# Spreading the scan's step-size products over pieces four to six of a gated feed-forward, and its softplus to piece seven

**Profiler page.** The page is one execution under the profiler, slowest core; times in us unless marked ns, Lnnn a source line. Parts: engine busy times, 40 slices in busy tenths (PEclk is TensorE's granted clock), DMA queues, the critical chain, the costliest instruction groups (busy, mean ns, idle before and its releaser), DMA issues.

```text
span 674.1 us, 8180 instructions; the slowest of 8 cores (669.1 to 674.1 us)
## 1 busy us (share of the span) xinstructions
PE 590.0 (88%) x2634; PEld 440.1 (65%) x2634; DVE 493.7 (73%) x771; ACT 395.2 (59%) x708; POOL 381.3 (57%) x352
## 2 busy tenths in 40 slices
PE   1878899899999899895779979999999999999765
PEld 0666664677787677674567757677676868776422
DVE  2587569616989899846787877878787888885474
ACT  4476647478356545233768655767676676766324
POOL 2135563154826554025579997787979697665200
PEclk9998999997999798896798979999999999999969
DMA  8715362165717974303513434342514442217000
GB/s 248 237 59 147 111 177 74 33 199 171 202 53 216 260 184 143 116 0 69 150 32 71 106 71 106 54 107 49 99 45 75 101 55 70 56 33 257 1 0 32
DMA packets 32681, 71.91 MB, mean 107 GB/s; under 512 B 5584, under 2 KB 10960, under 8 KB 32000
## 3 DMA queue, kind: packets, MB, share of 16 engines
q1 hardware_dynamic: 32640, 71.40, 40.3%
HBM read 60.97 MB, written 4.92 MB: 98 GB/s over the span
## 4 chain that ended last, share of the span: by engine, by line
PE 33%; DVE 11%; issue 4%; ACT 3%; POOL 2%; DVEq 0%; ACTq 0%
PE pair_o L2235 7%; PE pair_o L2218 5%; PE pair_t L2269 3%; DVE scan_state L2082 3%; PE pair_g L111 2%; PE pair_g L113 2%; PE pair_g L112 2%; PE pair_s L111 2%; PE pair_s L113 2%; PE pair_s L112 2%; PE pair_s L2205 2%; PE pair_s L2206 2%; DVE X L2077 1%; DVE pair_nmax L2064 1%; DVE pair_qr_swapped L2042 1%
## 5 line engine op out<-in xcount | busy, mean ns | idle before, releaser
L2082 DVE TENSOR_TENSOR_SCAN scan_state<-scan_da,scan_state 128x512 f32<-128x512 f32 x64 | 101.3, 1583 | 5.9 <-POOL scan_state L1860 5.2
L1860 POOL TENSOR_TENSOR scan_state<-scan_u,scan_rows_b 128x512 f32<-128x512 f32 x64 | 99.1, 1550 | 0.8 <-DMA scan_rows_c<-bc_dram 0.8
L1874 POOL TENSOR_TENSOR scan_state<-scan_state,scan_rows_c 128x256 f32<-128x256 f32 x64 | 53.5, 836 | 49.3 <-DVE scan_state L2082 49.3
L2064 DVE TENSOR_REDUCE pair_nmax<-pair_s 128x1 f32<-128x512 f32 x64 | 43.8, 684 | 36.8 <-PE pair_s L2206 36.8
L2235 PE MATMUL pair_o<-pair_pt,pair_v 128*128 128x256 f32 x256 | 62.6, 389 | 6.4 <-DVE X L2077 6.4
L1876 POOL TENSOR_TENSOR scan_y<-scan_y,scan_state 128x256 f32<-128x256 f32 x64 | 58.1, 908 | 5.0
L2235 PEld LDWEIGHTS pair_o<-pair_pt,pair_v 128*128 128x128 f32 x256 | 48.9, 194 | 16.4 <-issue 9.1
L111 PE MATMUL bank<-ffn_xt,ffn_wgu 128*128 128x512 f32 (+1 forms) x144 | 55.0, 382 | 5.2 <-DVE ffn_h L1234 3.5
L1992 ACT COPY pair_pt<-pair_t 128x512 f32<-128x512 f32 x64 | 37.5, 585 | 35.1 <-PE pair_t L2269 35.0
L112 PE MATMUL bank<-ffn_xt,ffn_wgu 128*128 128x512 f32 (+1 forms) x144 | 54.4, 377 | 0.0
L113 PE MATMUL bank<-ffn_xt,ffn_wgu 128*128 128x512 f32 (+1 forms) x144 | 54.3, 377 | 0.0
(11 more groups left out here) (299 smaller groups left out, 1632.2 us busy)
## 6 DMA issues: line engine op xcount, KB each, us to landing
ternary_raw<-in_ffn_w SPq DMA_DIRECT2D x24, 352.0 KB, 5.0
down_raw<-in_ffn_w SPq DMA_DIRECT2D x16, 512.0 KB, 5.5
ternary_abs<-in_ffn_w SPq DMA_DIRECT2D x20, 352.0 KB, 5.0
base<-in_pair_w SPq DMA_DIRECT2D x8, 576.0 KB, 5.2
wq_dram<-ternary_quant SPq DMA_DIRECT2D x24, 176.0 KB, 2.7
base<-in_ffn_w SPq DMA_DIRECT2D x16, 256.0 KB, 4.7
scan_rows_b<-bc_dram SPq DMA_DIRECT2D x16, 256.0 KB, 5.2
pair_wo<-in_pair_w SPq DMA_DIRECT2D x8, 512.0 KB, 6.0
```

The lines of the kernel that those rows point to most:

```text
L1860: pool.tensor_tensor(st[:, m % 3], g.u[:, ct], rows_b[:, n % NROW], ALU.mult).then_inc(s["dbu"], 1)
L1874: pool.tensor_tensor(own, own, rows_c[:, n % NROW], ALU.mult).then_inc(s["z"], 1)
L2064: dve.tensor_reduce(nmax[:, q:q + 1], sc[q % 2][:], AX_X, ALU.max, negate=True).then_inc(s["nmax"], 1)
L2082: dve.tensor_tensor_scan(st[:, n % 3], da[:, n % 2], st[:, n % 3], 0.0, ALU.mult, ALU.add).then_inc(s["scan"], 1)
```

**Timings so far.**

- median of 3 runs: 678.16 us (677.16 to 688.69)
- the profiled execution's own time: 676.17 us
- its span: 674.1 us (slowest of 8 cores, 669.1 to 674.1)
- TensorE busy: 590.0 us, 88%
- VectorE busy: 493.7 us, 73%
- ScalarE busy: 395.2 us, 59%
- GpSimd busy: 381.3 us, 57%
- granted TensorE clock, mean of a core: 0.945 to 0.958

**Reference program.**

```python
h   = silu(x @ w_gate) * (x @ w_up)          # first feed-forward, 2048 hidden columns
out = keep_2_of_4(h) @ w_down
low = scan_u @ x_proj_w.T                    # 16 columns for dt, 16 for B, 16 for C
dt  = softplus(low_dt @ dt_proj_w.T + dt_proj_b)     # 512 channels x 512 times, used by the scan
```

**Change tried.** The dt product of block 0 is placed between the gate and the up product of piece n = 3, that of block 1 within n = 4, that of block 2 within n = 5, and that of block 3 behind the up product of n = 5. The four softplus go from ScalarE's turn of n = 3 to that of n = 6, behind the rounding of the weights of piece 8 and ahead of the silu of piece 6. Nothing is added or left out. M is 4, CT is 4.

```diff
@@ -1095,7 +1095,7 @@
                             gate_up_hi(act, g, n + 2)
                         if c >= 2 and j == 2:
                             h_hi(c - 1)
-                        if n == 3:
+                        if n == M + 2:
                             for ct in range(CT):
                                 softplus(ct)
                         act.wait_ge(s["gu_ps"], n + 1)
@@ -1334,6 +1334,8 @@
                             pe.wait_ge(s["h"], n - 1)
                         for which, bank in enumerate((gp, up)):
                             done = gate_up(pe, g, n, which, bank[j % 2], slice(HALF if n < 2 else 0, NT))
+                            if which == 0 and M <= n + 1 <= M + 2:
+                                project_dt(n + 1 - M)
                         done.then_inc(s["gu_ps"], 1)
                         if n == 2 * M + 1:
                             pe.wait_ge(s["dt"], CT)
@@ -1342,8 +1344,8 @@
                             project_low()
                         if n == 2:
                             total()
-                            for ct in range(CT):
-                                project_dt(ct)
+                        if n == M + 1:
+                            project_dt(CT - 1)
                     if c > 1:
                         down_of(c - 1)
                 down_of(C0 - 1)
```

**Estimate beforehand.** TensorE was taken to set the pace where the change acts. Of at most 4.2 us gained (2.8 us clock, 1.39 us wait), 3.4 us were kept: 678.16 - 3.4 = 674.8 us, range 671.5 to 678.6 us.

**Effect.** Change in run time: -0.54%.

The changed kernel takes 675.45 us as the median of 8 runs, the kernel before 678.96 us as the median of its 8. The ratio of the undisturbed runs is 0.9946 with a 95% interval of 0.9925 to 0.9966, or about 3.7 us (678.96 x 0.0054), between 2.3 and 5.1 us: a small gain, but one clear of the scatter. In one of the changed kernel's eight runs (689.78 us; one of before took 688.69 us), and in nearly all executions of the experiments further down and of the kernel before beside them, some cores ran with 0.81 as their highest granted clock, which adds some 15 us to a whole time, so the experiments are read on the cores whose clock was 1.00 ahead of the stage.

A forecast was written before the change was run, and what follows sets the result against it.

The forecast's parts named there:

- The clock, predicted at 2.8 us: Piece 3 on TensorE: clock of 0.50 in 4.10 us and 0.82 in 4.00 us; full clock saves 2.8 us.
- Single products between dense pieces leave the clock at 1.00: Pieces 3 to 5 on TensorE: single dt products of about 1.07 us cause no fall of the granted clock.
- The 1.4 us wait ahead of piece 6: TensorE's 1.39 us wait for an h behind VectorE's comparison goes, as h of piece 3 comes earlier relative to pieces 4 to 6.
- The products' 4.28 us are moved and not saved: TensorE: all eight dt matmuls stay, so their 4.28 us are neither saved nor added to.
- The softplus in piece 6: ScalarE: block of about 5.0 us meets 3.12 us idle; silu about 2 us late, nothing charged as TensorE needs it for piece 8.
- kept back 0.8 us for this chain: VectorE chain toward the first down product: some loss likely, so 3.4 of the 4.2 us gain are kept.
- The way to the other side: Clock falls elsewhere, 2.8 us not saved; late silu of piece 6 delays first down product 2 us: about 681 us, no chance given.

**Why the prediction was right, and which of its terms were mis-sized.**

The prediction was 674.8 us; the measured median is 675.45 us, a gain of about 3.7 us against the 3.4 us forecast. The main cause: the four dt products no longer run in one burst of eight 16-row matmuls between piece 2 and the h of piece 3. With that, TensorE's clock no longer falls behind them, and the comparison on VectorE no longer keeps TensorE waiting ahead of piece 6. From the start of the low-rank product to the silu of piece 7 the kernel before took 45.4 us and the changed one 41.9 us, 3.5 us less, and the terms add up to it on the cores with the larger fall: 3.4 us from the clock, 1.4 us from the wait, less 1.4 us that the products cost more when spread.

- The clock, predicted at 2.8 us, was a little more: in the 16 us that begin 9 us after the start of the low-rank product the clock had a mean of 0.79 on five of the eight cores, 16 x 0.21 = 3.4 us of work, and 0.89 on three, 1.8 us; with the change 1.00 on all eight. The 2.8 us left out the end of the burst itself, where the windows of before have 0.86 in 4.50 us, another 0.6 us. With the burst put back on top of the change, the same stretch became 6.9 us longer, of which such a burst at full clock takes 3.70 us and the fall the other 3.2 us. The levels are 1.2 and 2.4 GHz (0.50 and 1.00), and TensorE was busy for 4.0 of every 4.0 us ahead of the fall and in it. The Trainium skill, in "TensorE: Matmul & The Clock Gate", section "What's actually happening", says that the gate is set by how busy the array has been of late; the two levels agree with this trace, and what the trace counts as busy (16 rows of the array at work, no idle time) did not keep the clock up.
- "Single products between dense pieces leave the clock at 1.00" held on all eight cores. On cores that otherwise have 1.00, two products in a row (1.98 us) leave it there too, both one piece apart and with only a gate product between the pairs; on the two cores of such a run whose highest granted clock was 0.81 it fell behind three of four pairs, to 0.50 on one of them.
- The 1.4 us wait ahead of piece 6, expected to go, went on all eight cores, and for the reason given: when the burst was broken but all four products were kept ahead of the h of piece 3, the clock stayed at 1.00 and the wait stayed as well (1.39 us).
- "The products' 4.28 us are moved and not saved" was mis-sized: at full clock a burst of four takes 3.70 us (0.93 us each), and a single product between dense ones takes 1.27 us, where the prediction had 1.07 us. That is 1.4 us lost to the spreading, which the prediction didn't charge, and it hid that the clock and the wait together were worth 4.8 us.
- The softplus in piece 6 was expected to make its silu about 2 us late, at no cost to TensorE in the next piece. It is 0.8 to 2.7 us late over the eight cores. Moved alone, it left the time to the silu of piece 7 as it was (45.4 us), but made the silu of piece 8 1.85 us later. Before, the silu of piece 8 comes 9.4 us after that of piece 7 on every core. With the change it is 9.5 to 9.6 us on the four cores whose silu of piece 6 starts 37.3 to 37.4 us after the low-rank product, and 10.9 to 11.9 us on the four where it starts 38.1 to 39.1 us after it. On those four the silu of piece 8 follows that of piece 6 by 14.67 us, each time: ranks, selection and rounding of the first group, on VectorE and ScalarE, start from the h of piece 6 and then set the pace. The prediction kept back 0.8 us for this chain. At piece 8 the gain is indeed 0.85 us smaller (2.65 us), but at piece 9 it is 3.4 us again, so most of this loss doesn't last.
- The way to the other side, a fall of the clock in another place with a late first down product, didn't come: from 9 to 45 us after the start of the low-rank product the changed kernel has 1.00 on every core.

That 3.4 us came so near to 3.7 us is in part luck. The sum was 2.8 + 1.4 - 0.8; what the runs show is 3.4 + 1.4 - 1.4. The 0.6 us missing from the fall of the clock and the 0.8 us kept back for a loss that doesn't last together cancel the 1.4 us of the spreading, which was put at nothing.

What the prediction didn't see is that the spreading and the place overlap. With the whole burst behind piece 5 the clock still fell, but for half as long (1.7 us), the burst was cheap (3.70 us), and the wait was filled: the stage ended at 135.0 us, with the change at 135.2 us, and before at 139.25 us. With the burst broken ahead of the h of piece 3 it ended at 138.0 us. So of the two halves of the edit, the later place is enough for the gain at the stage's end, and the spreading adds nothing to it that can be seen there. Why the fall costs 3.4 us of work behind the early burst on most cores and 1.7 us behind the late one isn't settled; with the same order of work both sizes occur on different cores.

The ScalarE price was read from the trace, and the two switches of table cost 1.28 us each, with the next activation 1.29 us after the load's start. The Trainium skill, in "ScalarE: Activation LUTs", section "What ACT_TABLE_LOAD costs", gives about 1283 ns for the load, which agrees, and about 1380 ns for a drain beside it, of which this trace shows nothing; the measurement decides.

**What to carry to other kernels.**

Where the granted clock falls while TensorE is fully busy, look at what it was busy with: a run of four fp32 products with 16 rows (3.7 to 4.3 us) was enough, two at a time (2.0 us) were not on cores at full clock, though they mostly were on cores held at 0.81. Breaking such a run costs as well, here 0.3 us for each product that stands alone, so pairs are the cheaper break at full clock; and ask first what the run holds up, since putting it whole behind the work that another engine waits for gave here as much as spreading it there, and more than breaking it where it stood (4.25 against 1.25 us at the stage's end). A gain in one engine ends where the next one is ahead of it: with the products in two pairs, behind pieces 2 and 3, TensorE was 0.9 us faster than with the change at piece 7, and the late silu behind the softplus had taken that back by piece 8. And set the sum of the terms against a common stretch, not only against the whole time: here two mis-sized terms and a reserve cancelled.

**What the runs showed of the hardware that was not expected.**

The clock fell to 0.50 although TensorE had no idle time in or ahead of the burst, and it did so behind every unbroken burst of four in the traces. The eight matmuls of the low-rank product, 128 rows by 48 columns and 3.63 us long, never made it fall on a core at full clock. The same burst cost a fall of 16 x 0.21 = 3.4 us of work on some cores and 1.8 us on others of the same execution. What a core at 1.00 bore without a fall, two products in a row (1.98 us), was followed by a fall to 0.50 on cores whose highest clock was 0.81 (2.38 us a pair there). Which property of the burst counts, its 16 rows, its number type or its length, was not separated by any run.
